# Per-batch scales for x, and the context's maxima spread over the attention steps, in a fused decoder kernel

### What is the reference?

```python
# attention: 16 heads of 32
q1, k1, q2, k2, v = (heads(x @ w.T) for w in (q1_w, k1_w, q2_w, k2_w, v_w))
attn1 = softmax(einsum('bhqd,bhkd->bhqk', q1, k1) / sqrt(32), axis=-1)
attn2 = softmax(einsum('bhqd,bhkd->bhqk', q2, k2) / sqrt(32), axis=-1)
out = einsum('bhqk,bhkd->bhqd', attn1 - lam * attn2, v)
x = layernorm(x + out.reshape(B, S, D) @ o_w.T)
# convolution: v = x (8 x 256 x 512), x1 = x2 = ctx, 32 filters k
kv = vr[:, :, :, None, :] * x2r[:, :, None, :, :]
y = irfft(rfft(kv, n=2 * L) * rfft(k, n=2 * L)[None, :, None, None, :], n=2 * L)[..., :L]
x = layernorm(x + einsum('bhijl,bhil->bhjl', y + kv * skip, x1r).reshape(B, D, L))
# feed forward with ternary weights, hidden size 1365
x = layernorm(x + (silu(x @ w1q.T) * (x @ w3q.T)) @ w2q.T)
```

### What was edited?

- x is loaded once, a batch at a time: batches 0 and 1 into `xT`, batches 2 to 7 into the rows of `y1T` that will take the transposed result later.
- Each batch of x has a scale of its own. Those of batches 0 and 1 come from GpSimd's all-reduce as before; those of the other six are found in the first step (six maxima, a transpose, a product with ones). The scale of the exponentials, a register before, is a column of a tile for each batch and softmax.
- The all-reduce's groups are reordered: the first holds x's batch 0 and the weights q1 and k1; the filter, lambda, x's batch 1, q2 and k2 are the second.
- The context's eight maxima are taken one a step, of loads into `xT`, the scale in the last step. It is applied by ScalarE to each filter's columns of the context, not to `y1T`.
- The low half of the output weight is made by VectorE, not by GpSimd.

```diff
-CK, CLAM, CX, CQ1, CK1, CQ2, CK2, CV, CO = range(9)
-NMAX = 9
+CX, CQ1, CK1, CK, CLAM, CX1, CQ2, CK2, CV, CO = range(10)
+W_COL = (CQ1, CK1, CQ2, CK2, CV, CO)
+NMAX = 10
...
+FIRST_X_HI_SLOTS, FIRST_X_LO_SLOTS = (11, 12), (13, 15)
+LATE_X = B - 2
+X_MAX_SLOTS, X_ROW_SLOT, X_PUT_SLOT, X_TAKE_SLOT, X_SCALE_SLOT = (3, 4, 5, 6, 7, 7), 8, 9, 9, 10
 CTX_CHUNKS = 8
-CTX_MAX_AT = ((0, 4), (0, 6), (0, 8), (0, 10), (0, 13), (0, 14), (1, 0), (1, 1))
-CTX_SUM_AT, CTX_ROW_AT, CTX_PUT_AT, CTX_TAKE_AT, CTX_SCALE_AT = (1, 2), (1, 3), (1, 3), (1, 4), (1, 4)
+CTX_MAX_AT = ((1, 2), (2, 2), (3, 2), (4, 2), (5, 2), (6, 2), (7, 1), (7, 3))
+CTX_LOAD_AT = ((0, 3), (1, 1), (2, 1), (3, 1), (4, 1), (5, 1), (6, 1), (6, 3))
+CTX_SUM_SLOT, CTX_ROW_SLOT, CTX_PUT_SLOT, CTX_TAKE_SLOT, CTX_SCALE_SLOT = 4, 5, 6, 6, 7
...
-OUT_HI_SLOTS, OUT_LO_SLOTS = (6, 10), (7, 11)
+OUT_HI_SLOTS, OUT_LO_AT = (6, 8), ((0, 14), (1, 2))
...
-PHASES = (slice(CK, CK1 + 1), slice(CQ2, CK2 + 1), slice(CV, CO + 1))
+PHASES = (slice(CX, CK1 + 1), slice(CK, CK2 + 1), slice(CV, CO + 1))
...
+        x_at = lambda n: xT[:, n, :] if n < 2 else t["y1T"][:, n, :]
+        scale_of_x = lambda n: t["scale"][:, (CX, CX1)[n]:(CX, CX1)[n] + 1] if n < 2 else x_scale[:, n - 2:n - 1]
...
-        ctx_chunk = lambda c: t["y1T"][:, c + 1, :] if 0 < c < CTX_CHUNKS - 1 else resid[:].rearrange("p s n -> p (s n)")
+        ctx_chunk = lambda c: xT[:, c % 2, :]
...
             def load_ctx(c):
-                if c == CTX_CHUNKS - 1:
-                    sp.wait_ge(cmax_done, 1)
-                elif c:
-                    sp.wait_ge(t["w_lo_ready"], part_count((c + 1) // 2, NBLK - 1))
+                if c < 2:
+                    sp.wait_ge(x_lo_ready, 4)
+                else:
+                    sp.wait_ge(cmax_done, c - 1)
...
-                    wait_alone(sp, x_hi_ready, n * 2, passed)
-                    wait_alone(sp, x_lo_ready, n * 2, passed)
-                    wait_alone(sp, xT_loaded, 16 * n, passed)
-                    sp.dma_start(xT[:, par, :], d["xT"][:, ds((n + 1) * (KC * S), KC * S)]).then_inc(xT_loaded, 16)
...
-                    if now == FIRST and blk == 2:
-                        load_ctx(CTX_CHUNKS - 1)
+                    if (b, blk) in CTX_LOAD_AT:
+                        load_ctx(CTX_LOAD_AT.index((b, blk)))
...
+            def load_x(n):
+                if n >= 2:
+                    sp.wait_ge(t["w_lo_ready"], part_count(n // 2, NBLK - 1))
+                sp.dma_start(x_at(n), d["xT"][:, n * KC * S:(n + 1) * KC * S]).then_inc(x_loaded[n], 16)
+
+            def load_weight(i):
                 sp.dma_start(staged(i), d["wproj"][:, i, :]).then_inc(w_loaded[i], 16)
-            sp.dma_start(xT[:, 1, :], d["xT"][:, KC * S:2 * KC * S]).then_inc(xT_loaded, 16)
-            sp.dma_start(w_chunk[:], d["wffn"][:, :, 0:CHUNK]).then_inc(chunk_loaded, 16)
-            load_ctx(0)
-            sp.wait_ge(t["w_lo_ready"], part_count(1, NBLK - 1))
-            sp.dma_start(staged(5), d["wproj"][:, 5, :]).then_inc(w_loaded[5], 16)
-            for c in (1, 2):
-                load_ctx(c)
-            sp.wait_ge(filt_lo_ready, 1)
-            sp.dma_start(d["filt_halves"].rearrange("a f n -> f a n"), filt_halves).then_inc(filt_stored, 16)
-            for blk in range(NBLK):
+
+            def stack_copies(blk):
                 sp.wait_ge(qk_lo, NBLK + blk + 1)
                 for row, halves in enumerate(STACK_HALVES):
                     sp.dma_start(stack[HD * row:HD * row + HD, blk, :, :, :, :], qk_at(blk)[:, halves, :, :]).then_inc(stacked[blk], 16)
-            for c in range(3, CTX_CHUNKS - 1):
-                load_ctx(c)
+
+            load_x(0)
+            load_weight(0)
+            load_weight(1)
+            load_weight(2)
+            sp.dma_start(filt, d["filt"]).then_inc(filt_loaded, 16)
+            sp.dma_start(lam[:], d["lam"].rearrange("(o h) -> o h", o=1).broadcast_to([P, H])).then_inc(lam_loaded, 16)
+            load_weight(3)
+            load_x(1)
+            load_weight(4)
+            sp.dma_start(w_chunk[:], d["wffn"][:, :, 0:CHUNK]).then_inc(chunk_loaded, 16)
+            sp.wait_ge(t["w_lo_ready"], part_count(1, NBLK - 1))
+            load_weight(5)
+            load_x(2)
+            load_x(3)
+            sp.wait_ge(filt_lo_ready, 1)
+            sp.dma_start(d["filt_halves"].rearrange("a f n -> f a n"), filt_halves).then_inc(filt_stored, 16)
+            stack_copies(0)
+            stack_copies(1)
+            for n in range(4, B):
+                load_x(n)
+            stack_copies(2)
+            stack_copies(3)
...
+                    if now == FIRST and slot == X_ROW_SLOT:
+                        pe.wait_ge(v_ready, SB)
+                        pe.wait_ge(xmax_done, LATE_X)
+                        pe.matmul(ps_g[0:LATE_X, 0:P], x_max[:], ident[:], start=True, stop=True, is_transpose=True,
+                                  skip_group_check=True).then_inc(x_row_done, 1)
+                    if now == FIRST and slot == X_TAKE_SLOT:
+                        pe.wait_ge(ones_ready, 1)
+                        pe.wait_ge(x_put, 1)
+                        pe.matmul(ps_g[:, P:P + LATE_X], ones[0:LATE_X, :], x_spread[:], start=True, stop=True, skip_group_check=True).then_inc(x_take_done, 1)
...
+                    if now == LAST and slot == CTX_ROW_SLOT:
                         pe.wait_ge(cmax_ready, 1)
-                        pe.matmul(ps_g[0:1, 0:P], ctx_max[:, CTX_CHUNKS:CTX_CHUNKS + 1], ident[:], start=True, stop=True, is_transpose=True,
+                        pe.matmul(ps_p[0:1, 1, 0:P], ctx_max[:, CTX_CHUNKS:CTX_CHUNKS + 1], ident[:], start=True, stop=True, is_transpose=True,
                                   skip_group_check=True).then_inc(ctx_row_done, 1)
...
             def split_x(n, par, k):
-                act.wait_ge(xT_loaded, n * 16)
+                act.wait_ge(x_loaded[n], 16)
                 wait(act, v_done, (n - 1) * SB)
-                act.activation(x_hi[:, par, x_part(k)], xT[:, par, x_part(k)], ACT.Copy, scale=x_scale).then_inc(x_hi_ready, 1)
+                if n >= 2:
+                    act.wait_ge(x_scales_ready, 1)
+                act.activation(x_hi[:, par, x_part(k)], x_at(n)[:, x_part(k)], ACT.Copy, scale=scale_of_x(n)).then_inc(x_hi_ready, 1)
...
-                               ACT.Copy, scale=t["ctx_scal"][:, 0:1]).then_inc(yT_ready, 1)
+                act.copy(pair[:, 2 * k:2 * k + 2, second, :], ps_g[:].rearrange("p (c s) -> p c s", c=2)).then_inc(yT_ready, 1)
...
-                                                 bias=neg_bias[:, slot % 2, w, s:s + 1], scale=score_scale[w],
+                                                 bias=neg_bias[:, slot % 2, w, s:s + 1], scale=t["score_scale"][:, 2 * b + w:2 * b + w + 1],
...
+                    x_slots = FIRST_X_HI_SLOTS if now == FIRST else X_HI_SLOTS
+                    if n + 1 < B and slot in x_slots:
+                        split_x(n + 1, par, x_slots.index(slot))
...
+                act.wait_ge(ctx_scale_ready, 1)
+                for h in range(2):
+                    act.wait_ge(t["cols_loaded"][h], 16)
+                    act.activation(t["ctx_cols"][h], t["ctx_cols"][h], ACT.Copy, scale=t["ctx_scal"][:, 0:1]).then_inc(t["cols_scaled"], 1)
...
-                    if now == FIRST and slot in OUT_LO_SLOTS:
-                        k = OUT_LO_SLOTS.index(slot)
-                        pool.wait_ge(t["w_hi_ready"], QK_PARTS + 2 + k)
-                        pool.tensor_scalar(weight_half(staged(5), k), weight_half(staged(5), k), t["scale"][:, CO:CO + 1], None, ALU.mult).then_inc(out_scaled, 1)
-                        pool.wait_ge(out_scaled, k + 1)
-                        pool.tensor_tensor(weight_half(t["w"](1, 5), k), weight_half(staged(5), k), weight_half(t["w"](0, 5), k), ALU.subtract)\
-                            .then_inc(out_lo_ready, 1)
...
+            def x_maximum(n):
+                dve.wait_ge(x_loaded[n], 16)
+                dve.tensor_reduce(x_max[:, n - 2:n - 1], x_at(n), AX, ALU.max, apply_absolute_value=True).then_inc(xmax_done, 1)
+
+            def x_put_rows():
+                dve.wait_ge(x_row_done, 1)
+                dve.tensor_reduce(x_row[:], ps_g[0:LATE_X, 0:P], AX, ALU.max).then_inc(x_put_chain, 1)
+                dve.wait_ge(x_put_chain, 1)
+                dve.tensor_scalar(x_spread[:], ident[0:LATE_X, 0:LATE_X], x_row[:], None, ALU.mult).then_inc(x_put, 1)
+
+            def x_scales():
+                dve.wait_ge(x_take_done, 1)
+                ch = Chain(dve, x_chain)
+                pow2, unscale, late = x_pow2[:, 0], x_pow2[:, 1], slice(2, B)
+                ch.then(dve.tensor_scalar(unscale, ps_g[:, P:P + LATE_X], 1e-30, None, ALU.max))
+                ch.then(dve.tensor_scalar(pow2.bitcast(I32), unscale.bitcast(I32), EXP_MASK, None, ALU.bitwise_and))
+                ch.then(dve.reciprocal(x_scale[:], pow2))
```

(118 more changed lines are left out.)

61 lines of the change are left out of this document (25 added, 36 removed).

### What does the profiler show before the change?

The page is one execution under the profiler, slowest core; times in us unless marked ns, Lnnn a source line. Parts: engine busy times, 40 slices in busy tenths (PEclk is TensorE's granted clock), DMA queues, the critical chain, the costliest instruction groups (busy, mean ns, idle before and its releaser), DMA issues. The chain is left out here.

```text
span 1065.5 us, 20427 instructions
## 1 busy us (share of the span) xinstructions
PE 939.9 (88%) x7237; PEld 655.8 (62%) x7237; DVE 770.8 (72%) x1443; ACT 620.2 (58%) x1739; POOL 460.6 (43%) x806
## 2 busy tenths in 40 slices
PE   0876899999999999986577999999999999999995
PEld 0754667767677777754344566666666666666663
DVE  7986888898989797988555657657575765657554
ACT  0767789999989989987467763323332232332131
POOL 0014323232323232333167645857567575756420
PEclk9998899999999999998788999999999999999998
DMA  9697646665686668672068755534544453454000
GB/s 364 184 176 163 110 66 134 116 134 115 129 161 130 130 119 179 122 170 68 21 184 246 227 133 120 140 92 112 138 129 109 115 143 92 112 135 115 20 12 29
DMA packets 67095, 138.35 MB, mean 130 GB/s; under 512 B 4817, under 2 KB 37649, under 8 KB 61617
## 3 DMA queue, kind: packets, MB, share of 16 engines
q1 hardware_dynamic: 66992, 137.04, 55.1%
HBM read 103.38 MB, written 16.86 MB: 113 GB/s over the span
## 5 line engine op out<-in xcount | busy, mean ns | idle before, releaser
L626 ACT ACTIVATE probs<-ps_s,neg_bias 128x256 f32<-128x256 f32 x512 | 237.2, 482 | 42.2 <-DVE neg_bias L851 41.2
L1249 PE MATMUL ps_c<-w_qkv,prod_hi 128*128 128x512 f16 (+3 forms) x1024 | 218.9, 305 | 14.5 <-DVE gated L1463 7.7
L1398 POOL TENSOR_TENSOR prod_lo<-prod,prod_hi 128x1024 f16<-128x1024 f32 x64 | 140.2, 2195 | 146.2 <-ACT prod_hi L1332 120.8
L844 DVE TENSOR_REDUCE row_max<-ps_s 128x4 f32<-128x1024 f32 x128 | 156.4, 1222 | 60.6 <-PE ps_s L420 59.5
L1292 PE MATMUL ps_h<-y_hi,w_qkv 128*128 128x256 f16 x704 | 158.4, 273 | 0.0
L1292 PE MATMUL ps_h<-y_lo,w_qkv 128*128 128x256 f16 x704 | 158.4, 273 | 0.0
L443 PE MATMUL ps_p<-x_halves,w_qkv 128*128 128x256 f16 x1344 | 156.2, 273 | 1.3 <-DVE qk L857 1.3
L1249 PE MATMUL ps_c<-w_qkv,prod_lo 128*128 128x512 f16 (+3 forms) x512 | 149.5, 305 | 0.0
L1249 PEld LDWEIGHTS ps_c<-w_qkv,prod_hi 128*128 128x128 f16 x1024 | 100.4, 99 | 78.6 <-issue 22.3
L443 PEld LDWEIGHTS ps_p<-x_halves,w_qkv 128*128 128x128 f16 x1344 | 131.6, 98 | 16.5 <-DVE qk L857 1.8
L1500 DVE SCALAR_TENSOR_TENSOR g<-h,ffn_scal,ps_h 128x256 f32<-128x256 f32 x88 | 41.9, 477 | 129.7 <-ACT h L1363 129.7
(11 more groups left out here) (212 smaller groups left out, 1704.5 us busy)
## 6 DMA issues: line engine op xcount, KB each, us to landing
stack<-qk SPq DMA_DIRECT2D x90, 256.0 KB, 6.2
x_halves<-in_ctx_gate SPq DMA_DIRECT2D x16, 1024.0 KB, 9.8
xT<-in_ctx_gate SPq DMA_DIRECT2D x16, 1024.0 KB, 7.1
w_chunk<-in_wffn SPq DMA_DIRECT2D x8, 1056.0 KB, 12.4
toeplitz<-filt_halves_dram SPq DMA_DIRECT2D x8, 1024.0 KB
w_qkv<-toeplitz SPq DMA_DIRECT2D x32, 256.0 KB, 4.5
late_pieces<-in_wpieces SPq DMA_DIRECT2D x7, 768.0 KB, 6.5
y1T<-in_wproj SPq DMA_DIRECT2D x5, 1024.0 KB, 15.4
```

What stands on the lines that cost most here:

```text
L626: ins = act.activation(probs[:, slot % 4, w, s, :], ps_s[:, 2 * (slot % 2) + w, s, :], ACT.Exp, bias=neg_bias[:, slot % 2, w, s:s + 1], sc ...
L844: dve.tensor_reduce(row_max[:, hp], ps_s[:, 2 * hp:2 * hp + 2], AX, ALU.max).then_inc(max_done, 1)
L1249: ins = pe.matmul(ps_c[:, n % 2, mb * P:D], x[:, h % 2, cols].rearrange("p g i j -> p (g i j)"), toep[:, h % TOEP_SLOTS, half, 0:D - mb * ...
L1398: pool.tensor_tensor(prod_lo[:, h % 2, at], prod[:, h % 2, at], prod_hi[:, h % 2, at], ALU.subtract).then_inc(lo_ready, 1)
```

### How long did it take before?

| | |
|---|---|
| Median of three runs | 1067.1 us |
| The profiled execution's own time, and its span | 1067.26 us, 1065.5 us |
| PE busy | 939.9 us (88%) |
| DVE busy | 770.8 us (72%) |
| ACT busy | 620.2 us (58%) |
| POOL busy | 460.6 us (43%) |
| Mean granted TensorE clock | 0.969 |
| DMA moved | 138.35 MB, mean 130 GB/s |

### What was expected?

The prediction took TensorE, VectorE and ScalarE, coupled slot by slot in attention's middle steps, as the bound, behind a serial VectorE chain. Sum: 1067 - 8 - 6 + 22 = 1075 us, 8 times in 10 between 1060 and 1090.

### Did it help?

Change in run time: +0.74%.

The changed kernel takes 1075.5 us (median of four runs, 1071.4 to 1078.7) where the kernel before takes 1066.8: slower by 8.7 us between the medians. The ratio, estimated over the runs, is 1.0074, with a 95% interval of 1.0055 to 1.0093, which is 6 to 10 us. The profiled execution took 1071.4 us, the lowest of the four, so the trace shows 4.1 us of the difference: its span is 1069.6 us against 1065.5.

The account below looks back on a forecast made before the run.

Parts of the forecast that it names:

- the exponentials' scale: Attention's 512 exponentials: scale from a tile's column adds 76 ns each, 39 us of ScalarE, 4.9 us in each 56 us step.
- How much of ScalarE's time reaches the end: Attention steps: about half of the 39 us, with a little for VectorE and the context's scale chain: 22 us slower.
- VectorE's added maxima: Full attention steps: the context's maxima add 1.2 us of VectorE to each; only a little reaches the end.
- The start: Before the first product: maxima done some 10 us earlier, about 2 given back by later maxima, 8 us gained.
- The first step: Step 0: ScalarE's 5.68 us idle for xT's second load goes, as x is there early; 5 to 6 us gained.
- The context's scale in the last step: Last attention step: the context's scale chain costs a little, counted within the 22 us slower.
- The way to the other side: Attention steps: ScalarE's added time fills only gaps, both gains stand alone, 1056 us; faster by over 0.2% given 0.2.

### Why was the prediction right?

The forecast was 1075 us and the time is 1075.5, and the mechanism that was named is the one that costs the time: the exponentials' scale. That the two agree to 0.5 us is luck. Several terms were off and offset one another, and the range given was 30 us wide.

**The main cause: the exponentials' scale became a tile's column.** 512 exponentials take 582 ns each instead of 482. With the scale read from registers again and everything else of the change kept, the kernel takes 1059.1 us, 16 us less than the changed one and 8.8 less than the kernel before. The reverse, the tile's column put into the kernel before and nothing else, takes 1082.8 us, 15 us more. The forecast took 76 ns apiece, from a register-scaled and a tile-scaled copy; the trace shows 100 in the mean of one exponential. The Trainium skill ("ScalarE: Activation LUTs", section "What ACT_TABLE_LOAD costs") has about 93 ns for each pointer operand; the trace agrees, with 100 ns in the mean. As an instruction starts before the one ahead of it has ended, the engine's busy time grows by less: 39.9 us over the whole kernel (631.7 with the registers, 671.6 with the column), or 78 ns for each exponential, and 40.6 us when the column is put into the kernel before (620.2 to 660.8). So the forecast's 39 us of ScalarE, and its 4.9 us in a step (measured: 4.8), came out.

**How much of ScalarE's time reaches the end.** The forecast said about half of 39 us, as ScalarE idled 5.2 us in 56. In a full step of the attention its work grows by 4.8 us, 50.48 to 55.28, and the step by 1.15, 55.70 to 56.85: three quarters fall into gaps in which ScalarE had waited for VectorE. What is left reaches TensorE through its four waits a step for ScalarE's copies, 3.72 us before and 4.86 after. With the registers the step is 55.67 again. Between the traces of the changed kernel and of the one with registers lie 12.2 us: 2.1 up to slot 3 of the second step, 8.1 in the six steps from there, 2.3 in the rest of the attention, and -0.3 behind it. The medians are 16 us apart, as the changed kernel's trace is of its fastest execution. In the kernel before with the tile's column the same six steps take 345.4 us instead of 333.9, and part of that is the granted clock: one step at a clock of 1.00 took 56.69 us and its neighbour at 0.97 took 58.34. The forecast's size, some 20 us, was a fifth to a third too high, and the reason given for it, a share of the idle time, has no part for the clock.

**VectorE's added maxima.** A 1.2 us maximum of the context in each full step was said to cost a little. It costs nothing there: cut to one column it leaves the step at 56.83 us, and with the register-fed exponentials the step with the full maxima is 55.67 us, as long as before.

**The start.** Half of a reduction in place of four, and the first batch of x and two weights loaded first, were to bring 8 us. The first product comes 7.2 us earlier (30.72 to 23.56), the first scores 5.8 (55.85 to 50.04): TensorE waits for the stacked copies 3.95 us instead of 2.57.

**The first step.** 5 to 6 us were to come from x lying ready where ScalarE had waited 5.68 us for its load. That wait is gone. From the first scores to the second step's slot 3 the gain is 4.7 us (82.32 to 77.59), although TensorE now waits 3.00 us there, in its own order, for the row maxima of x's late batches, a wait that the forecast left out. With the registers that wait is the same 3.00 us and the gain 6.3 us (82.32 to 75.99). So what the first step gives is the size forecast, and here too the exponentials' operand takes a part of it back. Both gains together come to 10.5 us instead of 14, and to 12.6 with the registers. In the traces of two more kernels that start as the changed one does, with the column, the mark stands 1.2 us later than in its own, so these figures hold to about 1 us.

**The context's scale in the last step.** It was put under "a little". Between slots 3 and 7 of the last step the kernel loses 3.7 us (14.00 to 17.68), and 2.72 us of that stretch are one wait of TensorE for VectorE's maximum of the context's row. With registers, where ScalarE's work in a step is as before, the stretch is still 17.06 us, so about 3 of the 3.7 us are not the operand's. With the product one slot later it is 14.61, but the next stretch grows from 13.53 to 15.34.

**The way to the other side**, that ScalarE's added time fills gaps alone and the kernel takes 1056 us, held for three quarters of that time in the steady steps, and not for the rest.

The sum by the runs: -8.8 us for everything but the exponentials' operand, where the forecast had -11.5 (14 gained, 2.5 lost), and +16 for the operand, where it had 19.5. The changed kernel's trace beside that of the kernel before has 10.5 us gained by slot 3 of the second step, 6.6 lost in six steps, 3.7 by slot 7 of the last step, and 4.3 from there to the end.

**What stays open.** The changed kernel's trace is of its fastest execution and shows 4.1 us of the 8.7. Its four runs rise from 1071.4 to 1078.7 us as their mean granted clock falls from 0.966 to 0.956. In which stretches the slower executions lose the clock no trace shows. From the first convolution product on the changed kernel takes 529.9 us and the one before 528.5; the kernel before with the tile's column, which scales no context columns there, takes 530.4. So a difference of this size also comes without the 32 added activations. They are not free of waits: in the changed kernel VectorE waits 6.3 us for them, as its page shows.

```profile
L1519 DVE TENSOR_TENSOR prod<-y1T,qk 128x1024 f32<-128x1024 f32 x64 | 87.8, 1373 | 9.5 <-ACT qk L1396 6.3
```

How much of that reaches the end no run isolates. Nor was the kernel tried with both the registers and the later chain.

### What carries over to other kernels?

Count the operands of an instruction that runs hundreds of times: a scale that changes once a batch can still be read into a register once a batch, and here that alone decides between 8.8 us gained and 8.7 us lost. An engine that idles a tenth of a step absorbs most of what is added to it, not all; measure the step between equal marks, with each engine's work beside it and the waits of the busiest engine. A small chain between engines costs what the engine that waits in its own order waits for it: put each link a slot later than the one it needs, and look where the chain then lies. Take a cost from a variant that lacks that one thing, not from a wait that looks large: in the first step the new chain's wait of 3.00 us seemed to be what was lost, but with the registers it is still there and the step gains 6.3 us instead of 4.7.

### What did the runs show of the hardware?

A tile's column as the scale of an activation adds about a tenth of a microsecond at both lengths seen. On 256 elements it is 100 ns (482 to 582). On 512 one pair of copies differs by 76 ns (637 to 713), and the copy of the transposed rows `y1T`, which this change turned from an activation with a column into a plain copy, by 112 (736 before, 624 after).

```profile
L612 ACT ACTIVATE y1T<-ps_g,ctx_scal 128x512 f32<-128x512 f32 x14 | 10.3, 736 | 0.0
```

```profile
L637 ACT COPY y1T<-ps_g 128x512 f32<-128x512 f32 x14 | 8.7, 624 | 0.0
```

With the scale in a register the exponential takes the same time whether the register is loaded anew for each batch or once: 479 ns against 482.

The same products take longer at a lower granted clock: with 452 or 453 matmuls a step took 53.65 us of TensorE's time at a mean granted clock of 0.97 and 52.00 at 1.00. The clock of the slower step was at 0.50 for some 3 us behind a wait of 1.85 us; a wait of 1.86 us in the next step was followed by no fall. The four kernels whose exponentials read the tile scatter more than the others as a rule: ten runs from 1068.2 (clock 0.973) to 1077.4 us (0.960) with six of the context's maxima cut to one column, against 1065.9 to 1069.4 in 19 runs of the kernel before (0.966 to 0.974). In those ten, time and clock go together; in the 19 they don't (1067.2 us at 0.966, 1068.5 at 0.974). What starts it is not seen.
